# First h1 layer as eight plain block products, with GpSimd's weight sums moved behind it

### What is the reference?

```python
x = x + xattn(layernorm(x), ctx, ctx, ctx)      # gelu_tanh(x@c.T) * (x@c.T), then @c, per batch
h = silu((ln(x) @ w1.T) * s1) * ((ln(x) @ w2.T) * s2)   # 256 -> 1024
h = gelu((h @ h1.T) * sh1)                      # 1024 -> 1024, exact gelu
h = gelu((h @ h2.T) * sh2)                      # 1024 -> 1024
x = x + (h @ w3.T) * s3                         # 1024 -> 256
```

### Which lines change?

The h1 layer of chunk 0 is computed with eight block products (`eight`), two accumulated for each output block, from four stored blocks of h1 of which each serves two products. A fourth h1 block, "A21", is stored for this. GpSimd sums the weight blocks after all but the last four of its statistics, in places of H1 that the layer's gelu outputs take later (`raw(q)`, `AREA`), h2's sums through the places of h1's; the gelu of a place waits for the store of its last sums. ScalarE's queue issues the loads of w1 and w2, and VectorE does one of the four copies. All reloads of weights for the ternary test are in chunk 0. The order of the first transposes is changed a little.

```diff
-            raw = [sb(f"raw{i}", [128, 4, 512], f32, early) for i in range(4)]
+EIGHT = ((0, 0, 0, 0, (0, 0)), (1, 4, 4, 0, (0, 0)), (0, 8, 0, 1, (0, 1)), (1, 12, 4, 1, (0, 1)),
+         (2, 8, 0, 1, (1, 1)), (3, 12, 4, 1, (1, 1)), (2, 16, 0, 0, (1, 0)), (3, 20, 4, 0, (1, 0)))
+        AREA = ((0, 0), (0, 1), (1, 1), (1, 0), (0, 1), (1, 1), (1, 0), (1, 1))
+        def raw(q):
+            a, half = AREA[q]
+            return H[1][:, 4 * a:4 * a + 4, half, :]
...
+            def load_raw(q):
+                if q >= 4:
+                    eng.wait_ge(s_S[max(p for p in range(q) if AREA[p] == AREA[q])], 16)
+                eng.dma_start(raw(q), (h1, h2)[layer_of(q)][:, q % 4, :, :]).then_inc(s_raw[q], 16)
...
             eng.dma_start(sc[:, :], cols).then_inc(s_sc, 16)
-            for n in range(4):
-                load_raw(n)
             block_out(0, 0)
+            block_out(0, 1)
             load_x(4)
             load_x(5)
             load_cf(2)
             load_ct(2)
...
+            load_w8(0)
+            load_w8(1)
+            block_out(0, 3)
+            block_out(0, 2)
+            load_w8(2)
+            for q in range(4):
+                load_raw(q)
+            for i in range(3):
+                block_out(1, i)
+            eng.dma_start(s3b[:, :], s3.broadcast_to([128, D])).then_inc(s_s3, 16)
+            eng.dma_start(wL, w3).then_inc(s_w3, 16)
             load_x(6)
             load_x(7)
+            load_check(0)
+            load_check(1)
+            sums_out(0)
+            sums_out(1)
             sums_out(2)
+            load_raw(4)
+            sums_out(3)
+            load_raw(5)
+            load_check(2)
             load_raw(6)
...
+            load_w8(3)
+            load_check(3)
             sums_out(4)
...
             load_cf(3)
             load_ct(3)
+            load_check(4)
+            sums_out(5)
+            load_raw(7)
+            load_check(5)
+            sums_out(6)
+            sums_out(7)
             for s in range(NP):
                 load_w(0, 1, s)
...
+            rstds(1, (0, 0), (0, 1), (1, 0), (1, 1), (0, 2), (0, 3), (1, 2), (1, 3), (0, 4), (0, 5), (1, 4), (1, 5))
+            for q in range(8):
+                combine(q)
             rstds(13, (0, 6), (0, 7), (1, 6), (1, 7))
...
+            def gelu8(i, m):
+                blk = EIGHT[i][4]
+                col = 16 + 4 * blk[0] + m
+                pair_done(eng, i, m)
+
+                eng.wait_ge(s_S[max(q for q in range(8) if AREA[q] == blk)], 16)
+                eng.activation(tile(target(0, 0), blk, m), bank8(i, m)[:, :], ACT.Gelu, scale=sc[:, col:col + 1]).then_inc(s_ge, 1)
...
+            def load_w12(i):
+                eng.dma_start(stage[i][:, :], w12[i % 2][:, i // 2, :]).then_inc(s_w12[i], 16)
...
+            def eight():
+                for i, (r, f0, _, _, _) in enumerate(EIGHT):
+                    weights_in(eng, r)
+                    for kk in range(4):
+                        f = f0 + kk
+                        eng.wait_ge(s_lo, f + 1)
+                        for m in range(4):
+                            if kk == 0 and i % 2 == 0:
+                                bank_free8(i, m)
+                            at = kk * 512 + m * 128
+                            for h in range(2):
+                                out_ = eng.matmul(bank8(i, m)[:, :], WR[r % WRING][:, at:at + 128], TR[:, f % RING, h, :],
+                                                  start=(i % 2 == 0 and kk == 0 and h == 0), stop=(i % 2 == 1 and kk == 3 and h == 1),
+                                                  skip_group_check=True)
...
```

More of the change, by code:

```diff
@@ L106, in xattn_ffn @@
         rs = sb("rs", [128, 2, 4, 2], f32)
-        wS = {n: nc.dram_tensor(f"blocks_{n}", [NP, 128, 4, 512], f32, kind="Internal").ap() for n in ("h1", "h2")}
+        wS = {n: nc.dram_tensor(f"blocks_{n}", [NP + 1, 128, 4, 512], f32, kind="Internal").ap() for n in ("h1", "h2")}
         wL = nc.dram_tensor("last_w", [128, 8, D], f32, kind="Internal").ap()
@@ L122, in xattn_ffn @@
         s_S = [sem(f"s_S{i}") for i in range(8)]
-        s_blk = [[sem(f"s_blk{n}{i}") for i in range(3)] for n in range(2)]
+        s_blk = [[sem(f"s_blk{n}{i}") for i in range(4 - n)] for n in range(2)]
         s_w3 = sem("s_w3")
@@ L174, in entry, with bank8, pair_done @@
         def entry(c, L, s):
-            return 15 * c + 7 * L + s
+            return ENTRIES[c, L] + s
         def product_done(eng, c, L, s, m):
             if m < 3:
-                eng.wait_ge(s_p, 3 * (14 * c + 7 * L + s) + m + 1)
+                eng.wait_ge(s_p, 12 + 3 * (7 * layer_no(c, L) + s) + m + 1)
             else:
                 eng.wait_ge(s_tf, fill(c, L, s, 3) + 1)
+        def bank8(i, m):
+            return P[4 * ((i // 2 + 1) % 2) + m]
+        def pair_done(eng, i, m):
+            if m < 3:
+                eng.wait_ge(s_p, 3 * (i // 2) + m + 1)
+            elif i == 3:
+                eng.wait_ge(s_u, 2)
+            else:
+                eng.wait_ge(s_tf, EIGHT[i][1] + 4)
         def weights_in(eng, r):
@@ L214, in xattn_ffn @@
         ORDER = []
[L215 to L223, removed]
+        for i in range(8):
+            ORDER.append(("eight", i))
+            if 1 <= i <= 6:
+                ORDER.append(("again", i - 1))
+        ORDER += [("h", 0, s) for s in (0, 5, 6)] + [("w3", 0), ("w3", 1)] + [("h", 1, s) for s in (0, 5, 6)]
         TESTS = len(ORDER)
         def tests_by(r):
[L228 to L231, removed]
+            if r < 4:
+                return ORDER.index(("eight", (2, 3, 6, 7)[r])) + 1
+            if r == ENTRIES[0, 2]:
+                return ORDER.index(("w3", 1)) + 1
+            n = 0
+            for c in range(NC):
+                for at in (0, 5, 6):
+                    if ENTRIES[c, 1] + at <= r:
+                        n = ORDER.index(("h", c, at)) + 1
+            return n
         block = ctx.enter_context(nc.Block())
@@ L272, in load_w @@
                 else:
-                    for n in range(4 * L, 4 * L + 4):
-                        eng.wait_ge(s_S[n], 16)
+                    for q in range(8):
+                        if layer_of(q) == L:
+                            eng.wait_ge(s_S[q], 16)
                 src = wS[("h1", "h2")[L]][STORED[s]].rearrange("p k o -> p (k o)")
@@ L284, in reuse, with load_check @@
             def reuse(r):
-                c, i = divmod(r, 15)
-                if i < 14:
-                    eng.wait_ge(s_tf, FILLS * c + 4 * (i + 1))
-                else:
-                    eng.wait_ge(s_tf, FILLS * (c + 1))
+                if r < 2:
+                    eng.wait_ge(s_u, r + 1)
+                elif r < 4:
+                    eng.wait_ge(s_tf, EIGHT[4 + r][1] + 4)
+                else:
+                    c, L = max(at for at, n in ENTRIES.items() if n <= r)
+                    if L < 2:
+                        eng.wait_ge(s_tf, fill(c, L, r - ENTRIES[c, L], 3) + 1)
+                    else:
+                        eng.wait_ge(s_tf, FILLED[c + 1, 0])
                 eng.wait_ge(s_ab, tests_by(r))
-            def load_check(c, i):
+            def load_check(i):
                 if i >= 2:
-                    eng.wait_ge(s_ab, ORDER.index(("again", c, i - 2)) + 1)
+                    eng.wait_ge(s_ab, ORDER.index(("again", i - 2)) + 1)
                 else:
-                    eng.wait_ge(s_s, 6 + 2 * c)
+                    eng.wait_ge(s_s, 6)
                 to = (xn[0], xt)[i % 2][:, :, :, :].rearrange("p a b d -> p (a b d)")
-                if c == 0:
+                if i < 4:
                     eng.dma_start(to, w12[i % 2][:, i // 2, :]).then_inc(s_chk[i % 2], 16)
@@ L367, in _ @@
                 eng.dma_start(out_v[b], xs[:, 2 * b:2 * b + 2, :]).then_inc(s_out, 16)
[L368 to L375, removed]
+            for s in range(3, NP):
+                load_w(1, 0, s)
             for s in range(NP):
@@ L475, in magnitude, with test_eight, test_h, test_again @@
                     eng.wait_ge(s_fl, i)
+                else:
+                    eng.wait_ge(s_g, 16)
                 eng.activation(SL[:, :, :].rearrange("p a t -> p (a t)"), a, ACT.Abs).then_inc(s_ab, 1)
-            def test_h(c, L, s):
-                r = entry(c, L, s)
+            def test_eight(i):
+                r = EIGHT[i][0]
+                half = 0 if i in (0, 1, 4, 5) else 1
                 weights_in(eng, r)
[L481 to L485, removed]
+                magnitude(ORDER.index(("eight", i)), WR[r % WRING][:, F * half:F * (half + 1)].bitcast(f32))
+            def test_h(c, s):
+                r = entry(c, 1, s)
+                weights_in(eng, r)
+                magnitude(ORDER.index(("h", c, s)), WR[r % WRING][:, F * c:F * (c + 1)].bitcast(f32))
+            def test_again(i):
+                eng.wait_ge(s_chk[i % 2], 16 * (i // 2 + 1))
```

(142 more changed lines are left out.)

124 lines of the change are left out of this document (49 added, 75 removed).

### What did one profiled run look like?

The page is one execution under the profiler, slowest core; times in us unless marked ns, Lnnn a source line. Parts: engine busy times, 40 slices in busy tenths (PEclk is TensorE's granted clock), DMA queues, the critical chain, the costliest instruction groups (busy, mean ns, idle before and its releaser), DMA issues.

```text
span 375.6 us, 4717 instructions
## 1 busy us (share of the span) xinstructions
PE 336.2 (90%) x1596; PEld 277.1 (74%) x1596; DVE 274.4 (73%) x473; ACT 217.4 (58%) x351; POOL 59.5 (16%) x72
## 2 busy tenths in 40 slices
PE   6599599896194999899999999899999999999995
PEld 4498377664072888788889987688888888888894
DVE  3685965997033887799977948458898878886784
ACT  2736236432233687775779544454958677685960
POOL 2182983946000000012000002000000000000000
PEclk9989969998577899999999999999999999999999
DMA  6998877799999253354344063000562542352003
GB/s 192 335 407 289 287 262 261 255 326 302 357 409 396 99 193 113 113 193 144 113 157 180 2 219 117 2 0 14 200 235 112 179 159 112 138 200 112 2 0 118
DMA packets 21481, 68.52 MB, mean 182 GB/s; under 512 B 1629, under 2 KB 6877, under 8 KB 16573
## 3 DMA queue, kind: packets, MB, share of 16 engines
q1 hardware_dynamic: 21452, 68.18, 51.1%
HBM read 57.69 MB, written 17.83 MB: 201 GB/s over the span
## 4 chain that ended last, share of the span: by engine, by line
PE 58%; DMA 18%; ACT 6%; DVE 5%; issue 5%; SPq 4%; POOL 2%; DVEq 0%; ACTq 0%
PE P L1042 38%; DMA blocks_h<-raw 12%; PE P L1002 9%; PE P L1064 8%; DMA stage<-in_w 3%; DMA raw<-in_h 3%; ACT TR L538 2%; SPq L259 1%; DVE SL L766 1%; ACT SL L476 1%; DVE H L760 1%; ACT H L565 1%; SPq L276 1%; DVE H L739 1%; PE P L960 1%
## 5 line engine op out<-in xcount | busy, mean ns | idle before, releaser
L1042 PE MATMUL P<-TR,WR 128*128 128x512 f32 x896 | 211.6, 398 | 19.4 <-ACT H L553 13.8
L1042 PEld LDWEIGHTS P<-TR,WR 128*128 128x128 f32 x896 | 171.7, 193 | 59.0 <-ACT H L553 16.1
L744 DVE TENSOR_TENSOR TR<-H,TR 128x512 fp32r<-128x512 f32 x112 | 80.3, 720 | 46.2 <-ACT TR L538 43.7
L538 ACT ACTIVATE TR<-H 128x512 fp32r<-128x512 f32 x112 | 69.7, 627 | 31.8 <-DVE H L739 31.3
L1002 PE MATMUL P<-X,W 128*128 128x512 f32 (+1 forms) x280 | 70.3, 400 | 6.9 <-DVE X L708 6.9
L1002 PEld LDWEIGHTS P<-X,W 128*128 128x128 f32 x280 | 51.0, 200 | 16.2 <-DVE X L708 5.1
L528 ACT ACTIVATE SL<-P,sc 128x512 f32<-128x512 f32 x32 | 21.9, 688 | 44.2 <-PE P L1002 44.2
L565 ACT ACTIVATE H<-H,sc 128x512 f32<-128x512 f32 x48 | 34.6, 720 | 19.7 <-DVE H L760 19.6
L553 ACT ACTIVATE H<-P 128x512 f32<-128x512 f32 x48 | 28.5, 593 | 30.0 <-DMA blocks_h<-raw 25.4
L739 DVE TENSOR_TENSOR H<-H 128x512 f32<-128x512 f32 x64 | 43.9, 719 | 0.0
L717 DVE SCALAR_TENSOR_TENSOR H<-P,sc,SL 128x512 f32<-128x512 f32 x32 | 23.7, 743 | 15.5 <-PE P L1002 13.5
(11 more groups left out here) (44 smaller groups left out, 189.7 us busy)
## 6 DMA issues: line engine op xcount, KB each, us to landing
WR<-blocks_h SPq DMA_DIRECT2D x28, 1024.0 KB, 4.8
raw<-in_h SPq DMA_DIRECT2D x8, 1024.0 KB, 10.8
blocks_h<-raw SPq DMA_DIRECT2D x8, 1024.0 KB, 12.0
blocks_h<-in_h SPq DMA_DIRECT2D x6, 1024.0 KB, 16.6
stage<-in_w SPq DMA_DIRECT2D x4, 512.0 KB, 8.7
WR<-last_w SPq DMA_DIRECT2D x2, 1024.0 KB, 4.8
xs<-in_x SPq DMA_DIRECT2D x7, 256.0 KB, 10.1
out<-xs SPq DMA_DIRECT2D x6, 256.0 KB, 6.3
```

The lines of the kernel that those rows point to most:

```text
L538: eng.activation(TR[:, f % RING, 0, :], operand(c, L, s, kk), ACT.Copy).then_inc(s_hi, 1)
L744: eng.tensor_tensor(TR[:, f % RING, 1, :], operand(c, L, s, kk), TR[:, f % RING, 0, :].bitcast(f32), ALU.subtract).then_inc(s_lo, 1)
L1042: out_ = eng.matmul(bank(c, L, s, m)[:, :], WR[r % WRING][:, at:at + 128], TR[:, f % RING, h, :], start=(s in FRESH and kk == 0 and h == 0 ...
```

### What were the times without the change?

| | before |
|---|---|
| median of 3 runs | 376.32 us |
| the profiled execution | 377.34 us, span 375.6 us |
| TensorE matmul (PE) busy | 336.2 us (90%) |
| VectorE (DVE) busy | 274.4 us (73%) |
| ScalarE (ACT) busy | 217.4 us (58%) |
| GpSimd (POOL) busy | 59.5 us (16%) |
| chain that ended last | PE 58%, DMA 18%, ACT 6%, DVE 5% |
| WR<-blocks_h loads | 28 of 1024 KB, median 4.8 us to landing |
| blocks_h<-raw stores | 8 of 1024 KB, median 12.0 us |
| raw<-in_h loads | 8 of 1024 KB, median 10.8 us |
| blocks_h<-in_h copies | 6 of 1024 KB, median 16.6 us |

### What did the forecast say?

It took TensorE to be bound by weights in the first h1 layer: 376.3 - 14.3 (22 us of waits and clock less 7.7 for more matmuls) - 3 (layer 1) + 3 (late h2) = 362.0 us, range 355.5 to 369.0.

### Did it help?

Faster: a run takes 3.7% less time than it did.

| | before | after |
|---|---|---|
| median (runs) | 376.35 us (375.21 to 377.34, 4) | 363.17 us (359.16 to 364.17, 4) |
| ratio, 95% interval | | 0.9626 (0.9559 to 0.9693) |
| the profiled execution | 377.34 us, span 375.6 us | 359.16 us, span 357.4 us |
| mean granted clock | 0.952 | 1.000 |
| first matmul of the h1 layer | 72.50 us | 64.36 us |

The kernel became 13.2 us faster. The profiled execution of after was its fastest and that of before its slowest, so the traces differ by 18.2 us; the other executions of after have spans of 359.6 to 362.4 us with mean clocks of 0.991 to 0.995.

The account below looks back on a forecast made before the run.

Parts of the forecast that it names:

- TensorE is bound by weights: First h1 layer, 72.50 to 119.01 us: TensorE waits for summed weight blocks; 22 us of waits and slow clock go.
- The term for the eighth product: First h1 layer: eight plain products in place of seven add 32 matmuls, costing 7.7 us.
- The term for layer 1: Layer 1: GpSimd's sums no longer run beside it, slowing VectorE's scaling and the clock; 3 us gained.
- The charge of 3 us for the late h2 layer: Start of h2 layer: last sums stored near 128 us, gelu waits for them, TensorE wants it at 134 us; 3 us lost.
- The w1, w2 loads by ScalarE: Loads of w1 and w2, issued by ScalarE: counted as nothing.
- The rival of 382 us: Stores and loads keep 11 to 12 us, h2 layer starts 20 us late, about 382 us; slower by over 0.5% given 0.05.

### Why was the prediction right, and where its reasons were not?

**The outcome.** I predicted 362.0 us (355.5 to 369.0), faster; 363.17 us were measured. The sum was 22 us of waits and slow clock removed from the first h1 layer, 7.7 us for an eighth product added, 3 us gained in layer 1, 3 us lost to a late h2 layer. That the total came within 1.2 us is luck: the traces give 27.4 us removed, 9.5 us for the eighth product, 8.1 us gained in layer 1, 9.2 us lost beside GpSimd's sums, and 1.3 us gained after the last matmul. That is 18.2 us between the traces, of which 13.2 us are left between the medians.

**The main cause.** In the h1 and h2 layers of chunk 0 the kernel before waited for transfers that later work needed: when the four rounds of h2's sums (load 1 MB, sum, store 1 MB) were left out of it, the two layers took 101.75 us in place of 129.17 and the kernel 348.6 us in place of 376.4. With transfers of the same size put back in the same places of SyncE's order, copies from DRAM to DRAM for which nothing on chip waited, it took 372.5 us. So most of the 27 us went to crowded or late transfers (a DMA share of 0.96 from 72.5 to 119 us, 0.97 with the traffic put back, 0.71 without it) and to the clock that was lower between the rests (0.81). How much is the crowding and how much SyncE's waits in its order, no run tells apart. The change removes the deadlines: eight plain products need four loads in place of seven, three issued before the layer starts, and none of them waits for a sum. From 64.4 to 129.85 us the DMA engines still carry about 18 MB (281 GB/s for 65.49 us), against about 16 MB in 46.5 us before, and TensorE rests little. That the deadlines and not the traffic made the rests, the changed kernel without GpSimd's sums bears out: with all transfers in place and a DMA share of 0.89, TensorE rested 0.5 us in the eight products. What the plain products, the new order of the queue and the new places give each, no run tells apart.

**The step "TensorE is bound by weights" failed in the main.** I took the waits for loads of h1's summed blocks. With these loads waiting for no sum the kernel before took 371.8 us, so they were worth 4.6 us (1.4 to 8.5 by the interval). Of the rests of TensorE in the trace before, which sum to 18.4 us, 13.8 us were ended by ScalarE's copy of a product, and ScalarE had itself waited 25.4 us for h2's stores out of the room of H1. What that copy had itself waited for should have been looked up. The size of the term was off too: 22 us up to 119 us, where 27.4 us were to be had over both layers.

**The term for the eighth product held.** I had 7.7 us. With the sums out of the way the eight and the seven products took 111.28 us, against 101.75 for seven and seven in the kernel before without h2's rounds: 9.5 us. Two short rests (0.54 and 1.31 us) are in it, of which the kernel before has the second too (1.07 us at 159.38 us), so 7.7 us are left, of which 32 matmuls at the pace of these products (57.42 us for 252) are 7.3. The two kernels differ in more than the product, so this is no measurement of it alone.

**The term for layer 1 was mis-sized, and its other side was missed.** I gave 3 us; layer 1 ended 8.1 us earlier. 6.0 us of that are GpSimd's sums moved away: with them beside layer 1 again the h1 layer started at 70.35 us in place of 64.36. But the sums went beside the eight products, where VectorE's subtraction of two operands in SBUF took 1.77 us in place of 0.69. The same pair of kernels shows it: 120.43 us for the two layers with the sums there, 114.13 us with h1's sums beside layer 1. 6.0 us won, 6.3 us lost: 4.8 in the eight products, 1.2 in the wait for the h2 layer's first weights, 0.3 behind it. The kernel with the sums beside layer 1 had the lower median, 358.9 against 363.2 us (the intervals of the ratios overlap by a hair), so the move of GpSimd's work behind layer 1 shows no gain. The remaining 2.1 us of layer 1 came with the sums beside it, so from something else in the change; no run says from what. VectorE's slow scaling beside GpSimd stood in the trace of before; I gave it a price in layer 1 and did not carry it to the new place.

The Trainium skill has the reason on the page "SBUF — State Buffer", section "Who interferes with whom": a VectorE instruction with two SBUF inputs contends with a GpSimd instruction that reads SBUF. By that rule the subtraction had to slow down, and the trace agrees: 0.69 us alone, 1.77 beside the sums, and GpSimd's sum 1.29 alone, 1.74 beside it. VectorE's product with one input in PSUM stayed at 0.75 us in both.

**The charge of 3 us for the late h2 layer held in part.** I had the last sums stored near 128 us, and the gelus that wait for them, and so the h2 layer, late. The chain of waits has that store end at 127.3 us, although the rounds began at 59.5 and not at 66 us, since a round took 5.6 to 8.1 us and not 5.2. TensorE's rests at the start of the h2 layer sum to 4.6 us. But the first and longest of them, 1.69 us, was for the layer's first block of weights: SyncE issued its load at 122.77 us, right behind that store, and it landed 7.0 us later. That wait I had not foreseen. The rests that gelus ended sum to 1.9 us, and 1.3 us of that stay with the sums left out.

**The sum that the runs give,** for the two layers of chunk 0: 129.17 - 27.4 (h2's rounds with their traffic) + 9.5 (the eighth product) + 9.15 (GpSimd's sums beside it) = 120.4 us. Each term is the difference between two kernels that ran, so that they add up proves nothing; it only shows the sizes side by side. Together with 8.1 us before them and 1.3 us after them this is the 18.2 us between the two traces. The 1.3 us lie behind the last matmul and are lost again with SyncE issuing the w1, w2 loads; what they are, no run shows. The medians differ by 13.2 us, because the other executions of the changed kernel are 2 to 5 us longer, at clocks of 0.991 to 0.995; where they lose it, no trace of them shows. The w1, w2 loads by ScalarE, which I had counted as nothing, show no gain: with SyncE issuing them the first matmul of layer 1 came at 17.77 us all the same, and the kernel took 360.8 us.

**The rival of 382 us** wanted stores and loads of 11 to 12 us, as before, and by them an h2 layer that starts 20 us late. The stores took 6.0 us in the median and the loads of a round 8.1 us, as the DMA share there fell to 0.84 to 0.89.

### What carries over to other kernels?

When a wait is ended by another engine, look up what that engine waited for, and go on until a transfer or an engine that was busy all along: here that led from TensorE over ScalarE to stores of another layer's weights. A plain algorithm with more arithmetic can win where the clever one has a deadline for data that are still being made: 9.5 us for the added product stood against 27.4 us of rests and slow clock, though 9.2 us were lost again beside GpSimd's sums. Without these sums the changed kernel took 350.9 us, so they are what is left to win. Work moved off one stage onto GpSimd's free time in another costs there what it cost before if VectorE reads two SBUF operands beside it: price the new place by the old one's rows.

### What was not expected of the hardware?

- VectorE operations of more kinds than the subtraction were slowed beside GpSimd's sums: VectorE's test of 1024 columns took 2.31 us beside the sums and 1.22 us alone, its pair of scalings 2.54 us beside them and 0.70 us alone.
- Removing one kind of waiter from a crowded queue moves the wait to the next: with no place held and the traffic put back, ScalarE waited 24.4 us for the reload of a test, about as long as the 25.4 us it had waited for the stores.
- After a rest of about 3 us the granted clock was 0.50 in the kernel before (1.2 GHz; four matmuls took 2.08 us). In the changed kernel, where the rest was 2.14 us, it stayed at 1.00 (2.4 GHz; 1.19 us). But in one execution with SyncE issuing the w1, w2 loads, with the same 2.14 us rest, it fell as well, one group later (2.05 us). The runs do not settle what decides it. The first two groups, before and after:

```profile
47.72 2.08 PE L1002 MATMUL P<-X,W 128*128 128x512 f32 x4 [3.00 <-DVE X L708]
```

```profile
42.03 1.19 PE L1097 MATMUL P<-X,W 128*128 128x512 f32 x4 [2.14 <-DVE X L773]
```
